# Start-up of a fused attention and feed-forward kernel: the weight test and its branch moved ahead of the second batch's output projection, weight copies spread over three engines

**Trace summary.** One profiled execution on the slowest core, in us unless ns is written; L12 is line 12 of the kernel. 1 busy time (PEld: TensorE's weight loads), 2 busy tenths in 40 slices (PEclk: granted clock), 3 DMA queues, 4 the chain that ended last, 5 costly groups with the idle time before them and its releaser, 6 DMA issues.

```text
span 556.1 us, 11605 instructions
## 1 busy us (share of the span) xinstructions
PE 536.8 (97%) x3580; PEld 405.2 (73%) x3580; DVE 452.8 (81%) x971; ACT 457.5 (82%) x943; POOL 198.7 (36%) x275
## 2 busy tenths in 40 slices
PE   7869999999999999999999999999999999999995
PEld 4445887768687786868777686877868687786774
DVE  5767869979797897978799797978889787988674
ACT  3966898888879888888979888797988889797774
POOL 3653434244343514435341443534144353310001
PEclk9988999999999999999999999999999999999999
DMA  8202100221111011111101111110111210010001
GB/s 273 80 22 58 57 2 21 40 58 39 58 31 44 19 38 57 38 57 38 39 18 38 57 38 57 35 43 16 44 51 38 57 38 19 1 33 6 4 18 38
DMA packets 28405, 23.81 MB, mean 43 GB/s; under 512 B 3552, under 2 KB 21472, under 8 KB 28384
## 3 DMA queue, kind: packets, MB, share of 16 engines
q1 hardware_dynamic: 28096, 23.43, 15.4%
q10 hardware_dynamic: 288, 0.10, 0.1%
HBM read 19.31 MB, written 4.22 MB: 42 GB/s over the span
## 4 chain that ended last, share of the span: by engine, by line
PE 90%; issue 1%; DVE 1%; ACT 1%; POOL 1%; POOLq 0%; DVEq 0%
PE fps L503 29%; PE fps L506 29%; PE ring L439 6%; PE ring L469 5%; PE ring L417 5%; PE ring L391 4%; PE ring L478 3%; PE ring L486 2%; PE ring L398 2%; PE fps L548 1%; PE fps L494 1%; PE ring L426 1%; PE ring L449 1%; DVE h L1071 1%; PE ring L456 0%
## 5 line engine op out<-in xcount | busy, mean ns | idle before, releaser
L503 PE MATMUL fps<-hid_hi,w_hi 128*128 128x512 f32 (+1 forms) x584 | 230.6, 396 | 0.0
L506 PE MATMUL fps<-hid_lo,w_hi 128*128 128x512 f32 (+1 forms) x584 | 227.3, 390 | 0.9 <-DVE hid_lo L1085 0.5
L503 PEld LDWEIGHTS fps<-hid_hi,w_hi 128*128 128x128 f32 x584 | 109.8, 188 | 26.0 <-issue 3.4
L823 ACT ACTIVATE hid_hi<-fps,col 128x512 fp32r<-128x512 f32 x127 | 89.7, 706 | 46.4 <-PE fps L506 46.3
L506 PEld LDWEIGHTS fps<-hid_lo,w_hi 128*128 128x128 f32 x584 | 109.8, 188 | 23.1 <-DVE hid_lo L1085 0.9
L1085 DVE TENSOR_TENSOR hid_lo<-fps,hid_hi 128x512 fp32r<-128x512 f32 x127 | 85.8, 684 | 18.6 <-ACT fps L825 18.0
L1071 DVE SCALAR_TENSOR_TENSOR h<-fps,col,gate_zo 128x512 f32<-128x512 f32 x64 | 47.6, 745 | 49.0 <-ACT gate_zo L810 42.8
L825 ACT ACTIVATE fps<-fps,col 128x512 f32<-128x512 f32 x127 | 86.0, 677 | 0.0
L774 ACT ACTIVATE phiT<-ring 128x512 f32<-128x512 f32 x127 | 77.2, 637 | 2.8 <-PE ring L417 1.4
L287 DVE TENSOR_TENSOR phi_k<-phi_k 128x896 f32<-128x896 f32 x64 | 67.9, 1084 | 0.2 <-ACT v_one L747 0.2
L1077 DVE TENSOR_TENSOR hid_lo<-h,hid_hi 128x512 fp32r<-128x512 f32 x64 | 54.4, 850 | 9.2 <-ACT hid_hi L815 7.6
(11 more groups left out here) (117 smaller groups left out, 936.5 us busy)
## 6 DMA issues: line engine op xcount, KB each, us to landing
x_res<-in_x SPq DMA_DIRECT2D x16, 256.0 KB, 3.9
x_nrm<-in_x SPq DMA_DIRECT2D x15, 256.0 KB, 2.8
out<-gate_zo SPq DMA_DIRECT2D x15, 256.0 KB, 2.4
x_cols<-in_xT SPq DMA_DIRECT2D x14, 256.0 KB, 2.7
rn_row<-rn_rows SPq DMA_DIRECT2D x14, 256.0 KB, 4.3
w_raw<-in_h SPq DMA_DIRECT2D x2, 1024.0 KB, 9.6
w_raw<-in_w SPq DMA_DIRECT2D x3, 256.0 KB, 4.3
sel_raw<-in_sel SPq DMA_DIRECT2D x1, 320.0 KB, 6.1
```

Of the source, the lines that this page charges most:

```text
L503: nc.tensor.matmul(out, w[:, o:o + P], hi, start=start, stop=False)
L506: return nc.tensor.matmul(out, w[:, o:o + P], lo, start=False, stop=stop)
L823: nc.scalar.activation(hid[1 - layer][0][:, m, :], fps[:, bank, :], ACT.Gelu, scale=scale)\
```

**Old kernel.**

- time, median of 3 runs (lowest, highest): 560.39 us (559.06, 560.48)
- profiled execution: its own time; span in the profile: 558.12 us; 556.1 us
- busy in the span: TensorE (PE), VectorE (DVE), ScalarE (ACT), GpSimd (POOL): 536.8, 452.8, 457.5, 198.7 us
- TensorE busy in the first 56 us: 44.14 us
- mean granted clock of TensorE, as a share of full speed: 0.992
- product tiles of k on VectorE (L287), mean: 1084 ns

**Task.**

```python
normed = rms_norm(x, gamma)
q, k, v = heads(normed @ w_q), heads(normed @ w_kv)        # 8 heads of 16
q, k = taylor(q * 16 ** -0.5), taylor(k)                   # [1, x, x_i*x_j * 0.5**0.5]
out = (q @ (k.T @ v)) / max(q @ sum(k), 1e-5)
x = layernorm(x + out @ w_out)
h = silu(lin(x, w1, s1)) * lin(x, w2, s2)                  # 128 -> 512; lin(x, w, s) = (x @ w.T) * s
h = gelu(lin(h, h1, hs1)); h = gelu(lin(h, h2, hs2))       # 512 -> 512, twice
x = layernorm(x + lin(h, w3, s3))                          # 512 -> 128
```

**Modification.** The five pieces of the weight test are cut anew: ScalarE takes two, VectorE three. The matmul over `lo_sums` goes between the main and the rest part of the attention output, and the reduction goes ahead of `normalise`. The 11 copies of 512 columns that fill `w_hi`, all on VectorE before, are shared: four on VectorE, five on GpSimd, two on ScalarE; TensorE waits for them by part, where a part is first used. In step 1 the projections `kv2`, `kv3` and `qT` are written to banks 1 to 3 of `fps` and not to the ring, and ScalarE copies q ahead of `kv2`. TensorE loads the number and branches right behind the projection of q; the output projection, the sums of q from 0 to 4 and both rests of q of batch 1, which stood before the branch, stand behind it, ahead of `transpose_x1`. VectorE makes the first product tile of k before it scales `x1`, the second one ahead of the low half of `x1`; GpSimd's `norm_of_x(2)` goes ahead of `k_small(1, 1)`.

```diff
@@ -54,6 +54,7 @@
 FIRST_ONLY = {"xT": 2}
+ELSEWHERE = {(1, "kv2"), (1, "kv3"), (1, "qT")}
 def is_positive(count):
@@ -77,6 +78,7 @@
         return per_step * (t - full) + writes_before(table, batches, full, what, bank)
     at = [w for w, _, _ in table].index(what)
     return sum(bank in (None, b) and (step < t or n < at) and 0 <= step - stage < FIRST_ONLY.get(w, batches)
+               and (step, w) not in ELSEWHERE
                for step in range(t + 1) for n, (w, stage, b) in enumerate(table))
...
@@ -130,9 +132,8 @@
         LOADS = (2, 1, 1, 1)
         w_parts = ((0, o3), (o3, oh1), (oh1, oh2), (oh2, WN))
-        middle_of_rest = oh1 + 3 * N + 5 * N // 2
-        CHECKS = ((0, o3, 0), (o3, oh1, 1), (oh1, oh1 + 3 * N, 2), (oh1 + 3 * N, middle_of_rest, 3),
-                  (middle_of_rest, WN, 3))
+        to_act = oh1 + 5 * N // 2
+        CHECKS = ((0, o3, 0), (o3, oh1, 1), (oh1, to_act, 2), (to_act, oh2, 2), (oh2, WN, 3))
         w_hi = sb("w_hi", [P, WN], F32R)
         w_raw = sb("w_raw", [P, WN])
...
@@ -266,13 +268,27 @@
             bank = ring[:, bank_of(RING, "xT"), :]
             return bank if t == 1 else bank.rearrange("c (j p) -> c j p", j=NT)
-        def round_weights(eng, ops, part):
-            a, b = w_parts[part]
+        FRONT_BANK = {"kv2": 1, "kv3": 2, "qT": 3}
+        def front_bank(t, what):
+            return fps[:, FRONT_BANK[what], :] if is_step(t, 1) and what in FRONT_BANK else ring[:, bank_of(RING, what), :]
+        def wait_kv(eng, t, j):
+            if is_step(t, 1) and j >= 2:
+                eng.wait_ge(front_free, j - 1)
+            else:
+                eng.wait_ge(ring_free[bank_of(RING, f"kv{j}")], read(RING, t, f"kv{j}"))
+        W_CHUNKS = [(b - a) // N for a, b in w_parts]
+        def weight_chunks(eng, part, chunks):
             eng.wait_ge(ffn_w_loaded[part], 16 * LOADS[part])
-            for c in range(a, b, N):
-                op = ops.tensor_copy(w_hi[:, c:c + N], w_raw[:, c:c + N])
-            op.then_inc(w_hi_ready[part], 1)
+            for n in chunks:
+                c = w_parts[part][0] + n * N
+                yield w_hi[:, c:c + N], w_raw[:, c:c + N]
         def low_bits(a, b):
             return w_raw[:, a:b].bitcast(mybir.dt.uint16).rearrange("p (n two) -> p n two", two=2)[:, :, 0]
...
@@ -386,23 +402,27 @@
                     pe.wait_ge(ring_free[bank_of(RING, "xT")], read(RING, t, "xT"))
                     if is_step(t, 0):
                         pe.wait_ge(qkv_w_ready, 7)
-                bank_wait(RING, ring_free, t, f"kv{j}")
+                if not (is_step(t, 1) and j >= 2):
+                    bank_wait(RING, ring_free, t, f"kv{j}")
                 for n, (x_part, w_part) in enumerate(((xnT_hi, w_qkv_hi), (xnT_hi, w_qkv_lo), (xnT_lo, w_qkv_hi))):
-                    mm = nc.tensor.matmul(ring[:, bank_of(RING, f"kv{j}"), 0:KV], x_part[:, j * P:(j + 1) * P],
+                    mm = nc.tensor.matmul(front_bank(t, f"kv{j}")[:, 0:KV], x_part[:, j * P:(j + 1) * P],
                                           w_part[:, 0:KV], start=(n == 0), stop=(n == 2))
-                mm.then_inc(ring_full, 1)
+                mm.then_inc(front_full if is_step(t, 1) and j >= 2 else ring_full, 1)
             def project_q(t):
-                bank_wait(RING, ring_free, t, "qT")
+                if not is_step(t, 1):
+                    bank_wait(RING, ring_free, t, "qT")
                 for n, (x_part, w_part) in enumerate(((xnT_hi, w_qkv_hi), (xnT_hi, w_qkv_lo), (xnT_lo, w_qkv_hi))):
-                    mm = nc.tensor.matmul(ring[:, bank_of(RING, "qT"), :], w_part[:, KV:], x_part[:, :],
+                    mm = nc.tensor.matmul(front_bank(t, "qT"), w_part[:, KV:], x_part[:, :],
                                           start=(n == 0), stop=(n == 2))
-                mm.then_inc(ring_full, 1)
+                mm.then_inc(front_full if is_step(t, 1) else ring_full, 1)
             def wait_q_lo(t, g):
                 if g == 0:
                     pe.wait_ge(q_lo_ready, t + 1)
+                elif is_step(t, 1):
+                    pe.wait_ge(q_front_ready, 1)
                 else:
                     pe.wait_ge(ring_free[bank_of(RING, "qT")], read(RING, t, "qT"))
...
@@ -583,11 +603,20 @@
             def steps_with(in_full):
                 def step(t, par, front, middle, ffn, tail):
                     if is_step(t, 2):
-                        for part in range(4):
-                            pe.wait_ge(w_hi_ready[part], 1)
+                        pe.wait_ge(w_out_loaded, 16)
+                        project_out(1)
+                        sums_of_q(1, 0)
+                        sums_of_q(1, 1)
+                        rest_of_q(1, 0)
+                        for f in (2, 3, 4):
+                            sums_of_q(1, f)
+                        rest_of_q(1, 1)
+                        pe.wait_ge(front_free, 2)
                         transpose_x1(1, 0)
                         sums_of_q(1, 5)
                         keep_busy(256, 3)
+                    if is_step(t, 2):
+                        pe.wait_ge(w_hi_ready[0], W_CHUNKS[0])
                     if ffn:
                         layer1(t, 0, in_full)
                     if ffn:
@@ -614,6 +643,8 @@
                     if front:
                         project_kv(t, 0)
                         project_kv(t, 1)
+                    if is_step(t, 2):
+                        pe.wait_ge(w_hi_ready[2], W_CHUNKS[2])
                     if ffn:
                         layer2(t, 0, (0, 1, 2), in_full)
                     if front:
@@ -636,6 +667,9 @@
                         layer2(t, 3, (0, 1, 2, 3), in_full)
                     if front:
                         sums_of_q(t, 0)
+                    if is_step(t, 2):
+                        pe.wait_ge(w_hi_ready[1], W_CHUNKS[1])
+                        pe.wait_ge(w_hi_ready[3], W_CHUNKS[3])
                     if ffn:
                         layer3(t, 0, (0, 1, 2), in_full)
                     if front:
@@ -684,9 +718,8 @@
                 return step
-            def keep_busy(columns, bank=0):
-                ones = v_one[:, :, :, :].rearrange("p j h e -> p (j h e)")
+            def keep_busy(columns, bank=0, ones=v_one[:, :, :, :].rearrange("p j h e -> p (j h e)")):
                 nc.tensor.matmul(fps[:, bank, 0:columns], ones[:, 0:P], ones[:, 0:columns], start=True, stop=True)
             pe.wait_ge(consts_set, 1)
...
@@ -699,27 +732,19 @@
                 transpose_rest(1)
                 transpose_x(1)
                 apply_main(1)
+                pe.wait_ge(lo_sums_ready, 2)
+                pe.wait_ge(first_lo_ready, 3)
+                nc.tensor.matmul(fps[0:1, 0, 0:len(CHECKS)], half_c, lo_sums[:, :], start=True, stop=True)\
+                    .then_inc(lo_sums_added, 1)
                 apply_rest(1)
                 for j in range(NT):
                     project_kv(1, j)
                 project_q(1)
-                pe.wait_ge(lo_sums_ready, len(CHECKS) - 1)
-                pe.wait_ge(first_lo_ready, 1)
-                nc.tensor.matmul(fps[0:1, 3, 0:len(CHECKS)], half_c, lo_sums[:, :], start=True, stop=True)\
-                    .then_inc(lo_sums_added, 1)
-                keep_busy(256)
-                pe.wait_ge(w_out_loaded, 16)
-                project_out(1)
-                sums_of_q(1, 0)
-                sums_of_q(1, 1)
-                rest_of_q(1, 0)
-                for f in (2, 3, 4):
-                    sums_of_q(1, f)
-                rest_of_q(1, 1)
             peeled(steps_with(False), 0)
             second_step()
             pe.wait_ge(lo_sum_ready, 1)
+            keep_busy(N, 0, sel_raw)
             lo_bits = pe.value_load(lo_sum[:, :].bitcast(mybir.dt.int32))
             with pe.If(lo_bits != 0):
                 steps_from_2(pe, steps_with(True))
...
@@ -793,6 +826,10 @@
                 unused = hid[1][1][:, :, :].rearrange("p k n -> p (k n)")
                 nc.scalar.activation(unused[:, 0:b - a], low_bits(a, b), ACT.Copy, accum_out=lo_sums[:, n:n + 1])\
                     .then_inc(lo_sums_ready, 1)
+            def round_weights(part, chunks):
+                for rounded, raw in weight_chunks(act, part, chunks):
+                    nc.scalar.activation(rounded, raw, ACT.Copy).then_inc(w_hi_ready[part], 1)
             def state_copy(t):
                 ring_copy(t, "state", st[:, :, :].rearrange("p g f -> p (g f)"),
@@ -872,8 +909,7 @@
                     act.wait_ge(sel_loaded, 16)
                     nc.scalar.activation(sel[:, :], sel_raw[:, :], ACT.Copy).then_inc(sel_ready, 1)
                 if is_step(t, 1):
-                    weights_low_bits(3)
-                    weights_low_bits(4)
+                    weights_low_bits(2)
                 if ffn:
                     gate_hi(t, 0)
                     silu(t, 2)
...
@@ -886,6 +922,8 @@
                     copy_kv(t, 1)
                 if ffn:
```

(79 more changed lines are left out.)

**Estimate beforehand.** TensorE, busy almost without a gap from about 44 us, was taken to bound the kernel. At the start 0.6 us lost and 1.0 us gained from the clock made it 0.4 us faster: 559.9 us, range 557.8 to 561.9.

**Outcome.** The kernel needs nearly the same time, 0.3% less.

The changed kernel takes 557.46 us (median of 17 runs, 556.76 to 559.06), the kernel before, run beside it, 559.10 us (17 runs, 557.24 to 560.85). The ratio is 0.997, with a 95% interval of 0.9961 to 0.9979: 1.6 us faster. The profiled execution took 556.76 us with a span of 554.7 us, 1.4 us shorter than before. Its mean granted clock was 0.999; in the other 16 runs it was 0.987 to 0.995.

What follows compares the result with a forecast made beforehand.

Steps and rivals of the forecast that it cites:

- 2.2 us of the gap before the transposes lie on the path: Before the transposes of x1: TensorE idles 4.1 us at the branch, about 2.2 us of it after x1 was there.
- The filler and the branch hold TensorE until about 35 us, so that the output projection comes 3 us later: Behind the projection of q: output projection starts near 35 instead of 31.77, residual sum at 36.1 instead of 33.27, 2.9 later.
- The free banks: Projections of step 1: with free banks the projection of q ends near 30.4 us instead of about 31.1.
- x1 comes at 41.1 us and layer 1 at 43.7, 0.6 us lost: First batch's feed-forward: transposes at 41.1 us instead of 40.49, layer 1 at about 43.7 instead of 43.08.
- The sum of squares and the product tile ahead of the low half of x1: VectorE behind the transposes: both run before the low half of x1; the product tile takes 1084 ns.
- the weight copies off the path: Shared weight copies are ready in time; ScalarE's two could delay x1's high half if the clock is low: about 562 us.
- The clock gives 1 us back: Layer 1: about 2.1 us ran at half rate before; now it should find the full clock, about 1 us gained.
- Nothing behind 44 us changes: From about 44 us on TensorE is almost gapless, so a saving or loss at the start carries unchanged to the end.

**Why the prediction was wrong.**

It said 559.9 us (557.8 to 561.9), 0.4 us faster, with no change as the likeliest outcome. Measured were 557.46 us against 559.10, 1.6 us faster. So the effect was 1.2 us larger than forecast; the rest of the distance between 559.9 and 557.46 comes from the time before, which was 560.39 us by the three runs known then and 559.10 by 17.

**The main cause of the gain.** In the kernel before, TensorE came to the branch behind sums of q that each wait for ScalarE, with nothing queued, and stood still for 4.1 us; the last 2.2 us of that came after x1 was there and were lost. In the changed kernel the branch stands behind matmuls that wait for nothing, the stream of instructions goes through it while they run, and 1 us of idle time is left, ahead of the output projection. With the branch alone put back behind the sums of q the kernel took 558.96 us, as much as before; in its trace the transposes started 1.3 us behind the end of x1's scaling (0.15 in the changed kernel), and layer 1 ran at the lower clock again, so the 1.5 us hold both. With the branch left early but one wait ahead of it, so that the queue was empty, TensorE stood still until 4.4 us after that wait and the kernel took 562.38 us.

Not all of the branch is hidden. The first line is the last transposition of the attention output before, the second one the same after:

```profile
30.95 0.71 DVE L1008 STREAM_TRANSPOSE att<-wide 128x512 f32<-128x512 f32 x1
```

```profile
30.07 0.71 DVE L1048 STREAM_TRANSPOSE att<-wide 128x512 f32<-128x512 f32 x1
```

The output projection needs it and starts 0.11 us behind its end before (31.66 to 31.77), but 0.68 us behind it in the changed kernel (30.78 to 31.46). With the branch put back behind the sums of q it was 0.10 us (31.70 to 31.80). So the early branch still holds the output projection up by some 0.6 us, and VectorE then waits 0.47 us for it ahead of the residual sum: about half a microsecond of the gain is lost there.

The traces of the five kernels with the branch in different surroundings follow. The waits of the first and the last row of the table are at these two lines, first before, then after:

```profile
35.87 0.48 PE L426 MATMUL ring<-qT,sel 128*128 128x512 f32 x1
```

```profile
26.07 0.19 PE L737 MATMUL fps<-lo_sums,const 128*1 128x5 f32 x2
```

| kernel | last wait that held TensorE's stream, us | fetch of instructions starts, us | next matmul behind the branch, us | from the wait | from the fetch |
|---|---|---|---|---|---|
| before | 35.87, the last rest of q | 37.4 | 40.49 | 4.6 | 3.1 |
| branch back behind the sums of q | 35.77, the last rest of q | 37.2 | 39.80 | 4.0 | 2.6 |
| one wait ahead of the branch | 31.85, ScalarE's copy | 33.4 | 36.26 | 4.4 | 2.9 |
| projections in the ring's banks | 30.17, the fourth projection | 31.7 | 34.55 | 4.4 | 2.8 |
| changed | 26.07, the matmul over the test's pieces | 28.8 | 31.46 | 5.4 | 2.7 |

Where the stream comes to the branch soon after a wait, the branch takes 4.0 to 4.6 us from there, and the fetch starts 1.5 us behind the wait in all four. In the changed kernel the last wait that can be seen to hold it lies further back, with 20 more matmuls of the program to be issued in between (the rest parts of the attention output, the projections, the filler), and it takes 5.4 us; that these 20 are the reason is inferred. The stretch behind the fetch is as long as in the others. What shows as idle time is this stretch less the matmuls that still run in it. A fetch of instructions goes with it. In the DMA view of the kernel before (37 to 38 us) and of the changed one (28 to 29.5 us) one piece of 0.02 MB appears on the queue q8 (columns: packets, MB, share of the DMA engines' time):

```profile
q8 instruction: 1, 0.02, 8.8%
```

```profile
q8 instruction: 1, 0.02, 4.7%
```

It starts at 37.4 us before, with TensorE idle, and at 28.8 after, while the projection of q is still to run. That this fetch is the branch's own is inferred from its time in the five traces; the view does not name its target. The Trainium skill, page "Runtime: NRT & Kernel Launch", section "Instruction fetch mechanics", says that instructions are fetched one block of 16 KiB after another, and that a taken branch to a target outside the pages held has to wait for the fetch of that page. The 0.02 MB on q8 and their time agree. Its page "Advanced Engine Details and Errata", section "Engine Queue Depths", gives TensorE a queue of 64. The trace of the changed kernel agrees so far that the fetch began at 28.8 us while TensorE was only at the first of the three matmuls of the projection of q, with the filler still behind them.

**Step by step.**

1. *2.2 us of the gap before the transposes lie on the path.* Right: the transposes follow x1 by 0.15 us in the changed kernel and by 2.2 us before.
2. *The filler and the branch hold TensorE until about 35 us, so that the output projection comes 3 us later.* This is the step that failed. It laid the branch's 4.1 us behind the last projection, as if the stream of instructions stood where the matmuls stand. The output projection started at 31.46 us, 0.3 us earlier than before and 3.5 us earlier than forecast. The projection of q ended at 29.6 and not at 30.4, which is 0.8 of the 3.5 (step 4); the other 2.7 are the branch that ran beside the matmuls. With the projections put back into the ring's banks it started at 34.55, in an execution that ran 1.2 us late from a fall of the clock near 12 us: the 35 us would have been near for that kernel, which took 559.84 us. The free banks, which the prediction counted as 0.7 us for the projections, are what makes the early branch pay.
3. *x1 comes at 41.1 us and layer 1 at 43.7, 0.6 us lost.* Follows from step 2: x1 was there at 38.02 and layer 1 started at 40.57, 2.5 us gained. From the residual sum to x1 it took 5.3 us and not the 5.0 of the kernel before, because GpSimd's power operation in between took 1.78 us instead of 1.01. The sum of squares and the product tile ahead of the low half of x1, rightly named, cost little: the high half was there at 39.44, the low half started at 39.73.
4. *Left out: ScalarE's piece of the test in step 0.* The first state was copied 0.87 us later before than after, 0.7 us of it because this piece kept ScalarE, and the attention output behind it was later by as much (30.95 against 30.07 for its last transposition). With a piece of 1280 columns put back there layer 1 came 0.5 us later. The diff showed the piece moved, and the timeline showed the state done before ScalarE was free; the prediction called the weight copies off the path, said nothing of the test, and did not look at which copy stood behind it.
5. *The clock gives 1 us back.* Wrong as a gain. In the profiled execution layer 1 did find the full clock and was 1 us shorter (from its start to the sum of q behind it: 42.49 - 40.57 = 1.9 us against 45.98 - 43.08 = 2.9). But the state behind it then waited 0.88 us for GpSimd's last product of k, which came late: the change puts `norm_of_x(2)` (1.71 us) ahead of these products, and the first two of GpSimd's operations for them took 0.85 and 1.07 us. Of the 3.5 us that TensorE was ahead at 42.49 only 2.4 were left behind the state. In a run whose clock fell, layer 1 up to the state took 1.5 us longer and the end of the state came some 0.4 us later. And the mean granted clock of the changed kernel was 0.999 in one run of 17 and 0.987 to 0.995 in the others, so the full clock is not even the rule.
6. *Nothing behind 44 us changes.* Wrong by 1.0 us in the other direction. VectorE, five instructions shorter ahead of the loop, stalls for 0.44 us in one half of the first pass and for 0.20 in five others, where it had 0.07, and TensorE was 2.42 us ahead at 49 us and 1.39 us ahead at the end. With five fills of one column added the stall was gone and the kernel took 556.21 us; with the fills at the very start, 556.33. Nothing in the diff or in the profile before tells of this term.

In sum, by the two profiled executions: 2.4 us won at the start, 1.0 us given back in the loop, 1.4 us left, against 1.6 us by the medians.

**What to carry to other kernels.**

A branch in TensorE's stream like this one, with its loaded number, costs its 4 us from the last instruction that had to wait, not from the end of the matmuls ahead of it; put it behind as many matmuls without open waits as there are, and give these banks of their own if need be. When a diff moves side work (a test, a weight copy) between engines, look in the timeline for the main path's next operation on the engine that it leaves, not only on the one that it joins. And when a change to the start moves the loop by a tenth of a microsecond per pass, compare gaps of untouched lines in the loop and try a few idle instructions more before reading anything into it.

**What the runs showed of the hardware that was not expected.**

- TensorE's load of a number and the branch on it take 4.0 to 4.6 us from the last wait ahead of them in four traces, 2.6 to 3.1 us of it behind the start of a fetch of instructions in all five. The matmuls issued ahead of the branch run on meanwhile: in the changed kernel until 30.48 us, 1.7 us behind the start of the fetch.
- VectorE took 0.07, 0.20 or 0.44 us between the same two groups in the loop, depending on whether five small instructions more stood at one of two places ahead of the loop: 1.1 to 1.25 us of the whole kernel by the medians, 1.0 us by the gaps. The two runs with them were the fastest of all.
- GpSimd's small power operation for the first layer norm took 1.01 us before and 1.78 us in the changed kernel, where VectorE runs a product tile beside it. GpSimd's first two operations for the small products of k took 0.85 and 1.07 us in the changed kernel, beside such tiles, and 0.22 us each with the branch put back, where no tile ran beside them. The Trainium skill, page "SBUF — State Buffer", section "SBUF: two separate sides", says that the two engines share a pair of ports that one of them holds for a whole instruction. The longer times agree, but no run here took the tile away alone, so the cause is argued and not shown.
